# A perceiver block on one core: the x2 sum moved ahead of a layer norm's last step on VectorE, and a bias add moved back on GpSimd

**Profile.** One profiled execution on the slowest core, in us unless ns is written; L12 is line 12 of the kernel. 1 busy time (PEld: TensorE's weight loads), 2 busy tenths in 40 slices (PEclk: granted clock), 3 DMA queues, 4 the chain that ended last, 5 costly groups with the idle time before them and its releaser, 6 DMA issues.

```text
span 630.3 us, 18405 instructions
## 1 busy us (share of the span) xinstructions
PE 480.9 (76%) x5739; PEld 397.0 (63%) x5770; DVE 469.6 (74%) x1417; ACT 400.5 (64%) x767; POOL 336.7 (53%) x486
## 2 busy tenths in 40 slices
PE   4488788777878787867867766467589999999960
PEld 1277677666766676655756655454358888888840
DVE  3258998999898999985988886665566666666644
ACT  2247777766776676652756654347659888888840
POOL 2213544355345534525688786755041888878842
PEclk9999998999898989985999996877879999999995
DMA  3463443434354357332653611452133444444249
GB/s 100 99 136 80 118 107 94 94 91 115 101 98 96 91 80 126 87 58 62 95 128 93 144 32 27 131 155 84 27 104 53 91 92 85 93 73 90 46 124 277
DMA packets 166703, 61.09 MB, mean 97 GB/s; under 512 B 116547, under 2 KB 163415, under 8 KB 166628
## 3 DMA queue, kind: packets, MB, share of 16 engines
q1 hardware_dynamic: 161968, 51.65, 37.0%
q0 software_dynamic: 4640, 8.48, 4.8%
q10 hardware_dynamic: 20, 0.01, 0.0%
HBM read 28.40 MB, written 23.28 MB: 82 GB/s over the span
## 4 chain that ended last, share of the span: by engine, by line
PE 35%; DVE 24%; issue 18%; POOL 11%; ACT 4%; DMA 3%; SPq 2%; DVEq 1%; POOLq 0%; ACTq 0%
PE bank L1311 9%; PE bank L1324 7%; DVE p_lo L356 4%; DVE O_tok L887 3%; PE bank L1160 3%; POOL listed L537 2%; POOL results L617 2%; DVE st L794 2%; POOL rstd L526 2%; DVE m_bf L902 2%; PE bank L1288 2%; PE bank L1151 2%; PE bank L1250 1%; PE bank L1255 1%; PE bank L1269 1%
## 5 line engine op out<-in xcount | busy, mean ns | idle before, releaser
L680 ACT ACTIVATE p<-bank 128x512 f32<-128x512 f32 x128 | 76.2, 595 | 58.6 <-PE bank L1255 25.8
L991 DVE TENSOR_TENSOR h_lo<-h,h_hi 128x512 f16<-128x512 f32 x112 | 77.4, 693 | 44.2 <-ACT h_hi L745 43.9
L902 DVE TENSOR_REDUCE m_bf<-bank 128x4 bf16<-128x512 f32 x128 | 86.9, 679 | 21.3 <-PE bank L1269 19.9
L1324 PE MATMUL bank<-W_hi,h_hi 128*128 (+1 forms) x448 | 83.3, 222 | 13.6 <-DVE h_lo L991 13.6
L617 POOL DMA_INDIRECT results<-y_sb,row_info x80 | 79.2, 991 | 19.4 <-issue 17.6
L356 POOL TENSOR_TENSOR p_lo<-p,p_hi 128x512 f16<-128x512 f32 x48 | 56.8, 1182 | 56.2 <-ACT p_hi L685 56.0
L537 POOL DMA_INDIRECT listed<-rows_of,row_no x64 | 64.9, 1014 | 40.0 <-DVE row_no L875 24.1
L685 ACT ACTIVATE p_hi<-p 128x512 f16<-128x512 f32 x128 | 80.6, 630 | 5.5
L1324 PE MATMUL bank<-W_lo,h_hi 128*128 (+1 forms) x448 | 82.9, 222 | 0.0
L1324 PE MATMUL bank<-W_hi,h_lo 128*128 (+1 forms) x448 | 82.8, 222 | 0.0
L742 ACT ACTIVATE h<-bank 128x512 f32<-128x512 f32 x112 | 66.8, 597 | 24.9 <-PE bank L1311 19.3
(11 more groups left out here) (198 smaller groups left out, 1361.9 us busy)
## 6 DMA issues: line engine op xcount, KB each, us to landing
k_rows<-k_parts SPq DMA_DIRECT2D x32, 256.0 KB, 2.7
Ks<-k_rows SPq DMA_DIRECT2D x128, 64.0 KB
ctx_in<-in_ctx SPq DMA_DIRECT2D x16, 256.0 KB, 3.3
Qs<-q_rows SPq DMA_DIRECT2D x128, 32.0 KB
w_in<-in_L_ffn_experts_w SPq DMA_DIRECT2D x16, 256.0 KB, 3.5
yt<-results SPq DMA_DIRECT2D x16, 256.0 KB, 5.2
x_all<-in_x SPq DMA_DIRECT2D x16, 128.0 KB, 2.6
q_rows<-q_parts SPq DMA_DIRECT2D x16, 128.0 KB, 2.4
```

What stands on the lines that cost most here:

```text
L680: act.activation(p32[:, s % 2, :], T_ps[s % 2][:, :], ACT.Exp, scale=XSCALE).then_inc(exp_done, 1)
L902: dve.tensor_reduce(m_bf[:, slot, :], M_ps[s % 2][:, :].rearrange("p (n k) -> p n k", k=SK), AX.X, ALU.max).then_inc(max_done, 1)
L991: dve.tensor_tensor(h_lo[k % RING][:, :], h32[k % RING][:, :], h_hi[k % RING][:, :], ALU.subtract).then_inc(hlo_done, 1)
L1324: last = pe.matmul(y[:, t * D:t * D + D], hh[k % RING][:, cols], ww[:, w(c)], start=(first and c == 0 and t == 0 and m == 0), stop=(end an ...
```

**Timings so far.**

| | us |
|---|---|
| three runs, median | 630.18 |
| lowest, highest | 629.41, 631.20 |
| profiled execution | 632.08 |
| its span, first to last instruction | 630.3 |
| TensorE busy | 480.9 (76%) |
| VectorE busy | 469.6 (74%) |
| ScalarE busy | 400.5 (64%) |
| GpSimd busy | 336.7 (53%) |

**Reference program.**

```
x = x + xattn(layernorm(x), ctx)      # 16 heads of 8, softmax over 128 context rows,
                                      # then layernorm of the result * gamma + beta
x = x + attn(layernorm(x))            # causal, one head of 128, softmax
x = x + ffn(layernorm(x))             # silu MLPs, top-2 of 8 experts + shared
```

**Patch.** On VectorE the sum for x2 of half `h-2` moves in slot 6 from behind `normalise("x1", ...)` to in front of it. On GpSimd `x1b` moves from slot 5 to slot 7, behind `p_lo` of unit 6 and in front of `xb`, and now waits until VectorE has finished both instructions of `x1n`. The root for x2 keeps its place in slot 0; the diff shows it as moved since it changes places in the text with `x1b`.

```diff
                     if s == 5 and valid(h - 1):
                         root("x1", h - 1)
-                        pool.wait_ge(x1_done, h)
+                    if s == 0 and valid(h - 3):
+                        root("x2", h - 3)
+                    if s == 7 and valid(h - 1):
+
+                        pool.wait_ge(normed["x1"], (h - 1) * 2 + 2)
                         pool.tensor_tensor(x1b[1 - r][:, :, :], x1[1 - r][:, :, :],
                                            bcast[:, 1:2, :].broadcast_to([P, 2, D]), ALU.add).then_inc(x1b_done, 1)
-                    if s == 0 and valid(h - 3):
-                        root("x2", h - 3)
...
-                    if s == 6 and valid(b):
-                        need(dve, mm["x1T"], b)
-                        normalise("x1", b, x1[1 - r], x1n)
...
                             last.then_inc(x2_done, 1)
+                    if s == 6 and valid(b):
+                        need(dve, mm["x1T"], b)
+                        normalise("x1", b, x1[1 - r], x1n)
```

**Estimate beforehand.** VectorE was taken as the busiest engine, its x1n blocked by GpSimd's x1b and p_lo, with TensorE waiting behind. Terms -4.8 - 2.1 + 0.4 = -6.5 us, from the median 630.18 to 623.7 us; range 619 to 629.

**Effect.** Run time went down by 0.88%.

| | before | with the change |
|---|---|---|
| median of 20 runs each, us | 631.33 | 625.37 |
| range, us | 628.29 to 634.12 | 623.41 to 629.91 |
| profiled execution, us | 632.08 | 624.41 |
| its span, us | 630.3 | 622.7 |

The ratio is 0.9912 [0.9893, 0.9932], which is 5.6 us less. One execution of the changed kernel took 1100 us; the range and the ratio leave it out, the median counts it.

The account below looks back on a forecast made before the run.

Parts of the forecast that it names:

- the mechanism in the early half steps: Early half steps: p_lo follows rstd, the sum fills blocked time, x1n ends 0.44 us sooner, xn then meets xb.
- The rival with both `xn` in front of `xb`: VectorE gets both xn in before xb: 0.53 us more in six half steps, -3.2, about 620.5 us; chance 0.12.
- both paths gain the same, so I take 0.44: Eleven half steps with p_lo right behind x1b: TensorE and VectorE paths gain alike, 11 x 0.44 = 4.8 us.
- The 0.43 us of VectorE: Half step at 195 us: xn ends at 198.22 instead of 198.65, so VectorE keeps 0.43 of its 0.96 us.
- I expect no more of them, but count one into either end: Spells of TensorE at 1.2 GHz: no more expected after the change; one more or less moves the result 1.6 us.
- with x1b behind p_lo the chain is shorter by about 0.7: 3 x 0.7 = 2.1 us: Three late half steps with table sends between x1b and p_lo: chain into TensorE's value products shortens, saving 2.1 us.
- the last two half steps, +0.4: Last two half steps: x1b adds 0.73 us to GpSimd's queue, the unblocked x1n pair takes 0.60; net +0.4 us.
- the forecast of -6.5: Whole kernel: sum of the three groups of half steps, -4.8 - 2.1 + 0.4 = -6.5 us.

Follow-up runs that it names:

- 1, VectorE part: Kernel before, with only the sum moved in front of x1n and x1b left in slot 5; 630.17 us, ratio 0.9972.
- 2, GpSimd part: Changed kernel with x1n back in front of the sum, so only x1b's move and new wait remain; 625.92 us, ratio 0.9934.
- 3, no wait: Changed kernel with x1b following p_lo as soon as x1 is there, without waiting for x1n; 628.70 us, ratio 0.9962.
- experiment 5: Changed kernel with x1b and xb moved behind the root for x2 in slot 0 of the next half step; 621.45 us, ratio 0.9827.
- Experiment 4: Changed kernel with the old order on both engines from half step 11 on; 625.21 us, ratio 0.9907.
- experiment 7: Changed kernel with x1b from half step 11 on moved from GpSimd to VectorE, behind x1n; 621.67 us, ratio 0.9839.
- experiment 6: Changed kernel with two sends in three late half steps moved behind p_lo of unit 6 and the bias adds; 626.18 us, ratio 0.9909.
- 8: Changed kernel with x1b and xb in slot 0 of the next half step, and x1b of half steps 11 to 16 on VectorE; 617.83 us, ratio 0.9786.

**Why the prediction was right, and where it was not.**

**Right: the mechanism in the early half steps.** Each step stood in the profile where it was looked for. `x1n` pairs fell to 0.91 to 1.12 us (0.90 forecast; the first of them, near 70 us, only to 1.43 to 1.52; the eleventh to 0.91 and 0.92, and in the third profile, beside a send, to 2.10), `xn` pairs rose to 1.05 (about 1.1 forecast), `p_lo` follows `rstd` directly, and TensorE's transposes of `x1n` wait about 1.0 us:

```profile
194.53 0.41 PE L1177 MATMUL bank<-ident,x1n 128*128 128x128 f32 x2 [1.03 <-DVE x1n L807]
```

The blocked pairs themselves were read rightly, too: the three edits each shift them as it says (one block gone in experiments 1 and 2, another one there in 3). The Trainium skill (SBUF — State Buffer, section "SBUF: two separate sides") states the lock that the prediction drew on. The pairs of experiments 1 and 3 agree with it: each ends 0.08 to 0.09 us after GpSimd's instruction (194.92 after `p_lo` at 194.84, 198.31 after `x1b` at 198.22). The rival with both `xn` in front of `xb` did not come, since `x1b` and `xb` alternate with the two `xn`.

**Too simple: "both paths gain the same, so I take 0.44".** One undisturbed half step gains 0.29 to 0.49 us, 0.36 on average. What sets it is read from the six orders. VectorE's blocked instructions are the sum of `x1n` and `xn` in 60 to 270 us, divided by ten:

| kernel | x1n + xn, us a half step | TensorE's wait for x1n, ten | sixth half step | half-clock stretches, first to tenth x1n |
|---|---|---|---|---|
| before | 2.43 | 14.1 | 20.89 | 4 |
| 2, GpSimd part | 2.25 | 10.0 | 20.67 | 2 |
| with the change | 2.09 | 10.6 | 20.58 | 1 |
| 1, VectorE part | 2.06 | 14.8 | 20.64 | 2 |
| 3, no wait | 2.03 | 14.6 | 20.56 | 3 |
| 5, slot 0 | 1.63 | 10.5 | 20.17 | 0 |

The half step follows the second column: 0.80 us less of blocked time gave 0.72 (experiment 5), 0.34 gave 0.31 (the change), 0.37 and 0.40 gave 0.25 and 0.33 with TensorE's wait unchanged. So VectorE's queue is most of the path in an undisturbed half step, as the stretch table had suggested, and TensorE's wait for `x1n` had room to spare. The 0.43 us of VectorE were the right quantity; 0.34 came. Small differences in the fourth column say little: with the change's own code up to half step 10, experiments 4 and 7 give 20.59 us and experiment 6 gives 20.42.

The times of the whole kernels do not follow that column. Experiments 1 and 3 shorten the sixth half step about as much as the change does and yet have ratios of 0.9972 and 0.9962, not 0.9912. The last column fits this in part, and so does TensorE's wait, which stays above 14 us in these two.

**Wrong: "I expect no more of them, but count one into either end".** The clock moved, and by more than one: of four half-clock stretches from the first to the tenth `x1n` one is left, and the fifth and the seventh half step have none, which is most of the 2.9 us beyond the shorter waits there. A new one stands late. In the second profile with the change the stretch from 312 to 332 us reads

```profile
312.00:332.00 20.00, 15.80 (x179) 13.14 (x177) 16.58 (x43) 12.48 (x27) 14.94 (x17) 0.83 0.46 92
```

against 0.91 granted in the second profile before; in all three of each it is 0.83 against 0.91 to 1.00. TensorE waits less for `x1n` in the early half steps; that this is why the stretches went, and what brought the late one, was not tested and stays open. Experiment 6, with as short a wait (10.2 us for ten) and three stretches, speaks against a simple rule.

**Wrong: "with x1b behind p_lo the chain is shorter by about 0.7: 3 x 0.7 = 2.1 us".** The chain that ended last, with the change, in the half step that answers to the earlier trace rows:

```profile
332.87 0.70 POOL rstd L526
...
336.08 1.17 POOL p_lo L356
337.25 1.17 POOL x1b L569
338.42 0.68 POOL xb L574
...
345.41 1.17 POOL p_lo L356
```

`p_lo` of unit 6 did come 0.76 us sooner (2.51 us after the end of `rstd`, 3.27 before). But GpSimd waits for no other engine from there to `p_lo` of unit 1, and that one starts 11.84 us after the end of `rstd`, 11.54 before: `x1b` was moved within a full stretch, not out of it. The prediction followed the chain to the first TensorE product only. Experiments 4 (old order there: same time) and 6 (`p_lo` sooner still: same time) agree on it, and in experiment 7, with `x1b` taken out, the stretch is shorter. From the twelfth to the fifteenth `x1n` the three profiles give 69.69, 70.92 and 70.94 us before and 71.13, 71.24 and 70.95 with the change. The term was 0 at best, not -2.1. What does set the length of these half steps stays open.

**Too small: the last two half steps, +0.4.** From the fifteenth to the sixteenth `x1n` it was 19.80, 19.74 and 19.74 us in the three profiles and is 20.83, 20.85 and 20.79: about 1.1 more. Experiment 4, with the old order, has 19.74 there, and experiment 7, with `x1b` off GpSimd, 19.69, so the new place of `x1b` on GpSimd is what costs it. The pair behind it was to last 0.60 us and lasts 0.81 (0.94 before). From the sixteenth `x1n` to the end the changed kernel is 1.4 us shorter; the reason is not known.

So the forecast of -6.5 held its size by two errors of opposite sign: 2.1 us that never came in the late half steps, and some 2.9 us in the early ones, mostly with the clock, that were not in the sum. That the size came out so near was luck; the 0.36 us of an undisturbed early half step was not.

**What to carry to other kernels.**

Where two engines share a lock, compare the mean of the same instruction at two places of the program; the excess is blocked time, and moving the partner pays in full only if it lands beside an instruction that doesn't need the lock: a move within the same group hands most of it on to the next instruction of that kind. Where a chain runs along one engine without a gap, follow it to the far end of the stretch before counting a reordering as a gain: here reordering left the far end where it was, and only work taken off that engine brought it forward. Look for the clock in several profiles of the same kernel, and in kernels that share the code of the stretch, since a change of a third of a microsecond in each step can come with a change of half-clock stretches worth as much.

**What the runs showed that was not expected.**

A GpSimd send of table rows can hold a VectorE instruction. With the change, VectorE in half step 12:

```profile
310.76 2.13 DVE L807 TENSOR_SCALAR xn<-x_all,mv,rstd 128x128 f32<-128x128 f32 x2
```

and GpSimd beside it:

```profile
310.64 0.96 POOL L537 DMA_INDIRECT listed<-rows_of,row_no  x1 [0.30 <-issue]
311.62 1.16 POOL L356 TENSOR_TENSOR p_lo<-p,p_hi 128x512 f16<-128x512 f32 x1
```

The first `xn` of this pair took 0.34 us in the middle of the send, the second 1.88: it waited for the rest of the send and for the whole of `p_lo`. The pair is as long (2.03 to 2.46 us) at this place in experiments 2, 3, 5, 7 and 8, which is over 1.4 us more than the 0.59 us of the `xn` pair that lies beside a send before (320.06 us). An `x1n` pair next to another send (309.65) lost only 0.1 us. Which moment of a send holds VectorE was not tried.

The other direction is there as well. Before, at 370 us, VectorE:

```profile
370.48 0.68 DVE L356 TENSOR_TENSOR p_lo<-p,p_hi 128x512 f16<-128x512 f32 x1
```

and GpSimd:

```profile
370.61 1.46 POOL L537 DMA_INDIRECT listed<-rows_of,row_no  x1 [0.20 <-issue]
372.37 0.96 POOL L537 DMA_INDIRECT listed<-rows_of,row_no  x1 [0.30 <-issue]
```

Before, the five sends that start in the first 0.3 us of a `p_lo` on VectorE take 1.21 to 1.46 us, the others in the attention part 0.95 to 1.13. The Trainium skill (SBUF — State Buffer, section "SBUF: two separate sides") tells of this direction for VectorE instructions in a 2-port mode, which keep GpSimd from writing a transfer's descriptors. These rows show a send made longer, beside a VectorE instruction with two inputs in SBUF; whether it is the descriptors that wait, they do not show.
